# Diffusion layer: Sobel differences moved from VectorE to GpSimd one unit ahead, and the reciprocal root written to the first convolution's PSUM banks

## The diff under test

The three VectorE operations of `sobel` are removed. GpSimd makes the same differences with three additions and subtractions, through a new tile `dif_two`, for unit u+2 in period u; so `sqy` and `sqx` get two buffers. ScalarE's `squares` now stand right behind the first seed and ahead of `norm`, and VectorE's `denominator` ahead of the first `add_up` (it stood behind it). The exponential writes `work_b` in PSUM in place of `rec` in SBUF, and therefore comes after the first convolution's flux has been read from there; VectorE's diffusivities read and write it there.

```diff
@@ ScalarE
+        def first_logarithm(u):
             wait(act, coef, u, 1)
             nc.scalar.activation(flat(rec[:]), flat(den[:]), ACT.Ln, bias=den_bias[:]).then_inc(den_log.sem, 1)
+
+        def first_exponential(u):
             wait(act, den_log, u, 1)
-            nc.scalar.activation(flat(rec[:]), flat(rec[:]), ACT.Exp, bias=root_bias[:], scale=-1.0
+            wait(act, ay_done, u, 1)
+            nc.scalar.activation(flat(work_b[:]), flat(rec[:]), ACT.Exp, bias=root_bias[:], scale=-1.0
                                  ).then_inc(rec_done.sem, 1)
...
             seed(u, 0)
+            if prepares:
+                squares(u + 1, 1 - par)
             if ahead:
                 norm(u + 2, par)
             seed(u, 1)
             if prepares:
-                squares(u + 1)
-                first_reciprocal(u + 1)
+                first_logarithm(u + 1)
                 flux_c(u + 1)
+                first_exponential(u + 1)
@@ GpSimd
+        def sobel(u, par):
+            cells = "p k r w -> p (k r) w"
+            wait(pool, rows_done, u, 3)
+            tt(dif_two[:, :, :, 0:W + 1].rearrange(cells), row_dif[:, :, :, 0:W + 1].rearrange(cells),
+               row_dif[:, :, :, 1:W + 2].rearrange(cells), ALU.add).then_inc(sobel_done.sem, 1)
+
+        def sobel_ends(u, par):
+            cells = "p k r w -> p (k r) w"
+            wait(pool, chan_done, u - 2, 5)
+            wait(pool, side_done, u - 2, 3)
+            wait(pool, coef, u - 2, 6)
+            wait(pool, sobel_done, u, 1)
+            tt(sqy[:, par].rearrange(cells), dif_two[:, :, :, 0:W].rearrange(cells),
+               dif_two[:, :, :, 1:W + 1].rearrange(cells), ALU.add).then_inc(sobel_done.sem, 1)
+            tt(sqx[:, par].rearrange(cells), row_sum[:, :, :, 2:W + 2].rearrange(cells),
+               row_sum[:, :, :, 0:W].rearrange(cells), ALU.subtract).then_inc(sobel_done.sem, 1)
...
             merge_sides(u, 0)
             if ahead:
                 rows(u + 2, par)
+                sobel(u + 2, par)
             merge_sides(u, 1)
+            if ahead:
+                sobel_ends(u + 2, par)
             add_source(u, par, 2)
@@ VectorE
-        def sobel(u):
-            def shifted(t, j):
-                return t[:, :, :, j:j + W].rearrange(cells)
-            wait(dve, rows_done, u, 2)
-            wait(dve, chan_done, u - 1, 5)
-            stt(sqy[:].rearrange(cells), shifted(row_dif, 1), 2.0, shifted(row_dif, 0), ALU.mult, ALU.add
-                ).then_inc(sobel_done.sem, 1)
-            wait(dve, rows_done, u, 3)
-            wait(dve, side_done, u - 1, 3)
-            wait(dve, sobel_done, u, 1)
-            tt(sqy[:].rearrange(cells), sqy[:].rearrange(cells), shifted(row_dif, 2), ALU.add).then_inc(sobel_done.sem, 1)
-            tt(sqx[:].rearrange(cells), shifted(row_sum, 2), shifted(row_sum, 0), ALU.subtract
-               ).then_inc(sobel_done.sem, 1)
...
-        def diffusivities(u):
+        def diffusivities(u, par):
+            qy, qx = flat(sqy[:, par]), flat(sqx[:, par])
             wait(dve, rec_done, u, 1)
-            stt(flat(den[:]), flat(den[:]), -4 * DT * DT, flat(rec[:]), ALU.add, ALU.mult).then_inc(coef.sem, 1)
+            stt(flat(den[:]), flat(den[:]), -4 * DT * DT, flat(work_b[:]), ALU.add, ALU.mult).then_inc(coef.sem, 1)
             wait(dve, coef, u, 2)
-            stt(flat(rec[:]), flat(den[:]), 2 * ROOT, flat(rec[:]), ALU.subtract, ALU.mult).then_inc(coef.sem, 1)
+            stt(flat(work_b[:]), flat(den[:]), 2 * ROOT, flat(work_b[:]), ALU.subtract, ALU.mult).then_inc(coef.sem, 1)
             wait(dve, coef, u, 3)
-            stt(flat(sqx[:]), flat(sqx[:]), 1.0, flat(rec[:]), ALU.add, ALU.mult).then_inc(coef.sem, 1)
-            stt(flat(sqy[:]), flat(sqy[:]), 1.0, flat(rec[:]), ALU.add, ALU.mult).then_inc(coef.sem, 1)
+            stt(qx, qx, 1.0, flat(work_b[:]), ALU.add, ALU.mult).then_inc(coef.sem, 1)
+            stt(qy, qy, 1.0, flat(work_b[:]), ALU.add, ALU.mult).then_inc(coef.sem, 1)
             wait(dve, coef, u, 5)
-            tt(flat(den[:]), flat(sqx[:]), flat(sqy[:]), ALU.add).then_inc(coef.sem, 1)
+            tt(flat(den[:]), qx, qy, ALU.add).then_inc(coef.sem, 1)
...
             side_pair(u, par, 0)
             if prepares:
-                sobel(u + 1)
+                denominator(u + 1, 1 - par)
             add_up(u, 0)
-            if prepares:
-                denominator(u + 1)
```

More of the change, by code:

```diff
@@ L1171, in diffusion_layer @@
     row_dif = sb("row_dif", [P, KC, ROWS, W + 2])
-    sqy = sb("sqy", [P, KC, ROWS, W])
-    sqx = sb("sqx", [P, KC, ROWS, W])
+    dif_two = sb("dif_two", [P, KC, ROWS, W + 2])
+    sqy = sb("sqy", [P, 2, KC, ROWS, W])
+    sqx = sb("sqx", [P, 2, KC, ROWS, W])
     den = sb("den", [P, KC, ROWS, W])
@@ L1345, in seed, with squares @@
             nc.scalar.copy(flat(state(it + 1)), flat(src2[:])).then_inc(seeded.sem, 1)
-        def squares(u):
+        def squares(u, par):
+            qy, qx = flat(sqy[:, par]), flat(sqx[:, par])
             wait(act, sobel_done, u, 2)
-            nc.scalar.activation(flat(sqy[:]), flat(sqy[:]), ACT.Square, scale=0.5).then_inc(squared.sem, 1)
+            nc.scalar.activation(qy, qy, ACT.Square, scale=0.5).then_inc(squared.sem, 1)
             wait(act, sobel_done, u, 3)
-            nc.scalar.activation(flat(sqx[:]), flat(sqx[:]), ACT.Square, scale=0.5).then_inc(squared.sem, 1)
+            nc.scalar.activation(qx, qx, ACT.Square, scale=0.5).then_inc(squared.sem, 1)
             wait(act, squared, u, 2)
             wait(act, dd_done, u - 1, 4)
-            nc.scalar.activation(flat(den[:]), flat(sqx[:]), ACT.Copy, bias=1.0 + 2 * DT).then_inc(den_x.sem, 1)
-        def first_reciprocal(u):
+            nc.scalar.activation(flat(den[:]), qx, ACT.Copy, bias=1.0 + 2 * DT).then_inc(den_x.sem, 1)
+        def first_logarithm(u):
             wait(act, coef, u, 1)
             nc.scalar.activation(flat(rec[:]), flat(den[:]), ACT.Ln, bias=den_bias[:]).then_inc(den_log.sem, 1)
+        def first_exponential(u):
             wait(act, den_log, u, 1)
-            nc.scalar.activation(flat(rec[:]), flat(rec[:]), ACT.Exp, bias=root_bias[:], scale=-1.0
+            wait(act, ay_done, u, 1)
+            nc.scalar.activation(flat(work_b[:]), flat(rec[:]), ACT.Exp, bias=root_bias[:], scale=-1.0
                                  ).then_inc(rec_done.sem, 1)
@@ L1422, in prep @@
             norm(u, par)
-            squares(u)
-            first_reciprocal(u)
+            squares(u, par)
+            first_logarithm(u)
             flux_c(u)
+            first_exponential(u)
             diffusivities(u, par)
@@ L1481, in channel_sums @@
         def channel_sums(u, par):
-            same = c_mid[:, par, SAME]
+            same, qy = c_mid[:, par, SAME], sqy[:, par]
             wait(pool, chan_done, u, 1)
-            tt(same[:, 1], chan[:, 0], sqy[:, 0], ALU.subtract).then_inc(chan_done.sem, 1)
-            tt(same[:, 0], chan[:, 1], sqy[:, 1], ALU.add).then_inc(chan_done.sem, 1)
+            tt(same[:, 1], chan[:, 0], qy[:, 0], ALU.subtract).then_inc(chan_done.sem, 1)
+            tt(same[:, 0], chan[:, 1], qy[:, 1], ALU.add).then_inc(chan_done.sem, 1)
             wait(pool, chan_done, u, 3)
-            tt(chan[:, 1], chan[:, 1], sqy[:, 1], ALU.subtract).then_inc(chan_done.sem, 1)
-            tt(chan[:, 0], chan[:, 0], sqy[:, 0], ALU.add).then_inc(chan_done.sem, 1)
+            tt(chan[:, 1], chan[:, 1], qy[:, 1], ALU.subtract).then_inc(chan_done.sem, 1)
+            tt(chan[:, 0], chan[:, 0], qy[:, 0], ALU.add).then_inc(chan_done.sem, 1)
         def side_factors(u, par):
@@ L1497, in side_factors @@
             wait(pool, side_done, u, 1)
-            tt(flat(c_left[:, par]), flat(c_right[:, par]), flat(sqx[:]), ALU.add).then_inc(side_done.sem, 1)
+            tt(flat(c_left[:, par]), flat(c_right[:, par]), flat(sqx[:, par]), ALU.add).then_inc(side_done.sem, 1)
             wait(pool, side_done, u, 2)
-            tt(flat(c_right[:, par]), flat(c_right[:, par]), flat(sqx[:]), ALU.subtract).then_inc(side_done.sem, 1)
+            tt(flat(c_right[:, par]), flat(c_right[:, par]), flat(sqx[:, par]), ALU.subtract).then_inc(side_done.sem, 1)
         def first_source(u, par):
@@ L1532, in prep @@
             rows(u, par)
+            sobel(u, par)
+            sobel_ends(u, par)
             channel_product(u)
@@ L1538, in prep @@
             rows(u + 1, 1 - par)
+            sobel(u + 1, 1 - par)
+            sobel_ends(u + 1, 1 - par)
         def finish(u):
@@ L1649, in denominator @@
-        def denominator(u):
+        def denominator(u, par):
             wait(dve, den_x, u, 1)
-            stt(flat(den[:]), flat(sqy[:]), 1.0 + 2 * DT, flat(den[:]), ALU.add, ALU.mult).then_inc(coef.sem, 1)
-        def diffusivities(u):
+            stt(flat(den[:]), flat(sqy[:, par]), 1.0 + 2 * DT, flat(den[:]), ALU.add, ALU.mult).then_inc(coef.sem, 1)
+        def diffusivities(u, par):
```

(10 more changed lines are left out.)

## What the kernel has to compute

```python
def _sobel(x):
    xp = jnp.pad(x, ((0, 0), (1, 1), (1, 1), (0, 0)), mode='reflect')
    top, mid, bot = (xp[:, :-2], xp[:, 1:-1], xp[:, 2:])
    gy = bot[:, :, :-2] + 2 * bot[:, :, 1:-1] + bot[:, :, 2:] - (top[:, :, :-2] + 2 * top[:, :, 1:-1] + top[:, :, 2:])
    gx = top[:, :, 2:] + 2 * mid[:, :, 2:] + bot[:, :, 2:] - (top[:, :, :-2] + 2 * mid[:, :, :-2] + bot[:, :, :-2])
    return (gy, gx)
...
g = jax.nn.relu(_bn(_dwconv(h, wg), ...))          # 3x3 depthwise convolutions
g1 = jax.nn.relu(_bn(_dwconv(h, wg1), ...))
gy, gx = _sobel(h)
Dx = 1.0 / (gy * gy / LAM2 + 1.0)
Dy = 1.0 / (gx * gx / LAM2 + 1.0)
ux = 0.5 * (jnp.roll(g, 1, axis=2) - jnp.roll(g, -1, axis=2))
vy = 0.5 * (jnp.roll(g1, 1, axis=3) - jnp.roll(g1, -1, axis=3))
Ax, Ay = (g * DT, g1 * DT)
Bx, By = (Dx * DT, Dy * DT)
E = (ux + vy) * DT
D = 1.0 / (1.0 + 2.0 * Bx + 2.0 * By)
cm_x, cp_x = (-Ax + 2.0 * Bx, Ax + 2.0 * Bx)
cm_y, cp_y = (-Ay + 2.0 * By, Ay + 2.0 * By)
c0 = 1.0 - 2.0 * Bx - 2.0 * By
for _ in range(5):
    prev = h
    h = D * (c0 * h0 - 2.0 * E * h + cm_x * jnp.roll(h, 1, axis=2) + cp_x * jnp.roll(h, -1, axis=2)
             + cm_y * jnp.roll(h, 1, axis=3) + cp_y * jnp.roll(h, -1, axis=3))
    h = h + D * (2.0 * DT) * fsrc
    h0 = prev
return jax.nn.relu(_bn(h, ...))
```

## The kernel as it stood

| | us |
|---|---|
| median of three runs | 24455.0 (24445.91 to 24457.65) |
| profiled execution: its own time | 24447.79 |
| profiled execution: span | 24446.0 |
| busy over the span: DVE / PE / POOL / ACT | 22686.3 / 21464.0 / 19885.0 / 13728.1 |
| mean granted TensorE clock | 0.971 of full speed |
| L1645 `sqy<-sqy,row_dif` on DVE, 126 units from 16200 us on | 397.3 (3153 ns each) |
| same unit's `sqy<-row_dif`, `sqx<-row_sum` on DVE | 153.2 and 152.6 (1216 and 1211 ns each) |

### Profiler output for the unedited kernel

How to read it: one execution, slowest core, us unless ns; L and a number is a source line. 1 busy time by engine, 2 the same in 40 slices (tenths; PEclk the granted TensorE clock), 3 DMA queues, 4 the chain that set the end, 5 groups by cost and what they waited for, 6 DMA issues and landing times. The chain is left out here.

```text
span 24446.0 us, 200601 instructions
## 1 busy us (share of the span) xinstructions
PE 21464.0 (88%) x56604; PEld 9732.6 (40%) x56604; DVE 22686.3 (93%) x19425; ACT 13728.1 (56%) x26642; POOL 19885.0 (81%) x10627
## 2 busy tenths in 40 slices
PE   3888888888888888888888888888889898888988
PEld 1444444444444444444444444433333333333333
DVE  7999999999999999999999999979999999999999
ACT  2666666666666666666666666633433334343343
POOL 3888888888888888888888888867777777777776
PEclk9999999999999999999999999999999999999999
DMA  3222222222222222222222222210000000000000
GB/s 148 83 82 82 82 82 82 83 82 82 82 82 82 84 82 82 81 82 82 82 82 83 83 81 82 83 38 27 27 30 27 30 27 30 27 27 30 27 30 24
DMA packets 474969, 1597.12 MB, mean 65 GB/s; under 512 B 37904, under 2 KB 237968, under 8 KB 338688
## 3 DMA queue, kind: packets, MB, share of 16 engines
q1 hardware_dynamic: 473856, 1584.29, 18.3%
HBM read 1445.74 MB, written 138.41 MB: 65 GB/s over the span
## 5 line engine op out<-in xcount | busy, mean ns | idle before, releaser
L532 POOL TENSOR_TENSOR hc<-hh,c_wide 128x1024 f32<-128x1024 f32 x4096 | 9625.9, 2358 | 1516.3 <-DVE hh L789 1500.2
L789 DVE TENSOR_TENSOR_SCAN hh<-dA_ps,hh 128x1024 f32<-128x1024 f32 x4096 | 9348.1, 2282 | 338.2 <-ACT dA_ps L584 338.2
L877 PE MATMUL y_ps<-hc,ident 128*128 128x512 f32 x13312 | 6427.0, 607 | 0.1
L584 ACT ACTIVATE dA_ps<-delta,decay 128x511 f32<-128x511 f32 x8192 | 5316.5, 681 | 1842.8 <-DVE hh L789 1827.0
L780 DVE TENSOR_TENSOR hh<-du,B_ps 128x1022 f32<-128x1022 f32 x4096 | 4923.0, 1202 | 689.8 <-PE B_ps L864 592.1
L877 PEld LDWEIGHTS y_ps<-hc,ident 128*128 128x128 f32 x13312 | 2589.7, 195 | 2411.6 <-issue 2261.2
L864 PE MATMUL B_ps<-bc,select 96*128 96x512 bf16 x4096 | 1619.4, 395 | 651.3 <-DVE hh L780 643.8
L1519 POOL TENSOR_TENSOR q_mid<-q_mid,src 128x1024 f32<-128x1024 f32 x384 | 907.8, 2364 | 1385.9 <-DVE q_mid L1587 1385.9
L910 PE MATMUL G<-xi,conv_of 128*128 128x512 f32 x4096 | 1947.9, 597 | 99.1 <-ACT z L691 69.2
L1750 PE MATMUL work_a<-sn,taps 128*128 128x508 f32 (+2 forms) x4608 | 2008.6, 588 | 15.7
L1750 PE MATMUL work_b<-sn,taps 128*128 128x508 f32 (+2 forms) x4608 | 2002.4, 587 | 3.4 <-ACT sn L1319 3.4
(11 more groups left out here) (200 smaller groups left out, 35151.2 us busy)
## 6 DMA issues: line engine op xcount, KB each, us to landing
c_wide<-c_dram SPq DMA_DIRECT2D x1024, 1024.0 KB, 4.6
xh<-x_dram SPq DMA_DIRECT2D x240, 384.0 KB, 4.7
stat_x<-in_x SPq DMA_DIRECT2D x32, 2048.0 KB, 8.3
xt<-in_x SPq DMA_DIRECT2D x128, 512.0 KB, 5.8
xr<-in_x SPq DMA_DIRECT2D x128, 512.0 KB, 5.8
x_dram<-x SPq DMA_DIRECT2D x128, 512.0 KB, 6.7
xres<-x_dram SPq DMA_DIRECT2D x128, 512.0 KB, 5.6
out<-ot SPq DMA_DIRECT2D x128, 512.0 KB, 3.2
```

Source lines behind the costliest of these rows:

```text
L532: tt(hc[:, v % HC], hh[:, v % HH], c_wide[:, v // CG % 2, v % CG].unsqueeze(1).broadcast_to([P, MH, T]), ALU.mult).then_inc(hC_done.sem, 1)
L584: last = nc.scalar.activation(dA_ps[:, v % 2, k, 1:T], delta[:, t % 2, m, 1:T], ACT.Exp, scale=decay[:, m, n:n + 1])
L789: nc.vector.tensor_tensor_scan(states, dA_ps[:, v % 2].rearrange("p k t -> p (k t)"), states, 0.0, ALU.mult, ALU.add).then_inc(scan_done.s ...
L877: last = nc.tensor.matmul(y_ps[:, k], ident[:], hc[:, v % HC, k], start=(n == 0), stop=(n == N - 1))
```

## Expected

VectorE was taken to set the pace in a unit's first two steps: 5.58 plus 1.05 us saved, less 2.2 us for waits, gives 4.4 us, times 127 about 560 us. Forecast 23895 us, 8 times in 10 between 23700 and 24130.

## Measured

Change in run time: -2.3%.

The changed kernel takes 23884.67 us in the median of four runs (23879.22 to 23893.04); the kernel before, run beside it, takes 24454.43 us. The ratio is 0.9768, 95% interval 0.9751 to 0.9785: 570 us or 2.3% less, by 127 units 4.49 us a unit. The prediction was 23895 us, 4.4 us a unit.

The account below looks back on a forecast made before the run.

Parts of the forecast that it names:

- What VectorE is rid of: First two steps of a unit: 5.58 us of Sobel operations leave VectorE, 1.05 us more from one diffusivity; 6.6 us in all.
- What does not come through: Deduction of 2.2 us a unit for new waits of VectorE's operations, leaving 4.4 us.
- the denominator might wait for GpSimd: VectorE's denominator still reads two SBUF tiles, so it may wait 0.5 to 2.5 us for a GpSimd operation.
- ScalarE's exponential: It now follows the first convolution's end, about when VectorE wants it; no size of its own within the 2.2 us.
- the last sum of the diffusivities: It still reads two SBUF tiles, so it may wait 0.5 to 2.5 us for a GpSimd operation.
- The bound by TensorE's waits: TensorE's two waits for VectorE's products, 1.69 and 4.96 us, cap the gain at 6.65 us a unit.
- The other side: Fuller GpSimd delivers second merge and sources late, exponential waits: 5 us a unit more, about 24530 us; slower given 0.04.
- the clock as a large part of the gain: Rival for the kernel before with TensorE's wait filled: 100 us or more faster, under 24350 us; no chance given.

## Review

### Why the prediction was right in its sum and where its steps missed

**The main cause.** The kernel is 570 us faster because VectorE no longer makes the three Sobel operations in the first of a unit's five steps, where the others had been waiting for it: that step is 4.47 us shorter (15.01 to 10.54), and the whole unit 4.47 us (64.85 to 60.38), which by 127 units is 568 us. (A unit is four image rows; its steps are the five iterations.) It needs the other half of the change to come out: with the Sobel operations on GpSimd but the root kept in SBUF, the kernel took 24450 us, just what it took before, as the second step lost the same 4.47 us. There VectorE's diffusivities, with two SBUF inputs each, and GpSimd's merge and Sobel operations took turns: three of the five took 2.80 to 3.25 us, where 1.2 us is their usual length. The root in PSUM without the Sobel move brought nothing measurable either (24435 us). The gain belongs to the pair.

**What VectorE is rid of: right.** The prediction took 5.58 us of Sobel operations, and 1.05 us for the first of the five diffusivity operations, which it read as waiting for GpSimd. That one came down from 2.27 to 1.22 us with the root in PSUM.

**What does not come through: the size was right, in part by luck.** The prediction took off 2.2 us a unit for new waits as one round sum; 6.63 - 4.47 = 2.16 us were lost, but half of it in a place that it had not named. In the first step 1.11 of the 5.58 us are missing. The prediction said that the denominator might wait for GpSimd; it never did (1.21 to 1.23 us in all 128 units). The reverse happened: it comes first, GpSimd's merge takes 3.27 us instead of 2.35, and VectorE's adding up waits 0.82 us for the merge, besides 0.27 us for TensorE, in one unit looked at (1.13 us together in the mean). So the step that failed is this one: the lock between the two engines costs the first step through GpSimd's delayed merge, not through VectorE's denominator. In the second step the 1.05 us are used up by ScalarE's exponential, for which VectorE waits 0.5 us in that unit (0.36 us in the mean of all), and by the last sum of the diffusivities, the one operation left with two SBUF inputs, 2.14 us in the mean instead of 1.23. Both of these had been named. With GpSimd's two last Sobel operations held back into its idle time the sum was down to 1.23 us and the kernel at 23706 us, 179 us faster still.

**The bound by TensorE's waits: right as a bound, but it left out the clock.** The prediction took TensorE's two waits for VectorE's products in a unit, 6.65 us, as the most that could be won, with TensorE's own work unchanged. The one in the second step is gone, and the one in the third is down from 4.91 to 3.00 us. But the time of the work behind the wait is not constant: in the kernel before, TensorE ran the matmuls behind it at a granted clock of 0.58, and in the changed kernel at 1.00, in one unit of each; before, 81 of 84 units had slow matmuls there (the first pair over 1.4 us instead of 1.1), and now 40 of 91. In the kernel before this was worth 115 us, as four throw-away matmuls a unit in that wait showed (24342 us). In the changed kernel it gave little, by an estimate from the steps, since no run fills the wait there: the fourth step, where it shows, is 0.37 us shorter and the fifth 0.10 longer, some 34 us of the 570. The changed kernel's own units agree: the 40 with slow matmuls take 60.60 us and the others 60.21, and with about half of the units freed of them that is 0.2 us a unit. The prediction had no term for this small gain: without it 2.43 us would have been lost instead of the 2.2 that it allowed.

**The other side did not come.** The way to a slower kernel was a GpSimd so full that it delivers the second step's merge late. Its new operations were put at 2.4 us each and took 1.90 us; it is busy 5043 of 6000 us, 51 of 60 a unit, and in one unit looked at the second step's merge is ready at 20040.4 us for an adding up at 20046.3.

**What the experiments' own expectations got wrong.** The root alone was expected to bring 130 us, and brought 12 us, within the noise; with TensorE's wait filled it brought 125 us against the kernel before with the same filling. So VectorE's saved microsecond had been eaten by TensorE's clock, which stayed low for longer behind a wait of 3.83 us (granted clock 0.50 over the next 4.8 us) than behind one of 4.96 us in the kernel before (0.58 over the next 4.1 us). Why it did is not settled here: no run varies the wait alone. The kernel before with the wait filled was expected at 24405 to 24450 us and took 24342 us, under the 24350 us that were to speak for the clock as a large part of the gain: the slow matmuls' effect on the fourth step had been put too low. GpSimd's held-back operations were expected to bring 90 to 115 us and brought 179: the clock's part, 0.3 us a unit in the fourth and fifth steps, had been left out, and the shorter wait for the exponential too. Putting the denominator back behind the first adding up was expected to cost 100 to 125 us and cost 18 us, no difference beyond the interval, since the second step gave back 1.09 of the 1.17 us.

### What to carry to other kernels

Before work is moved from VectorE to GpSimd, list the VectorE operations that will run beside it and have two SBUF inputs: each can wait for a whole GpSimd operation, and with four more of them, three of which waited, this kernel lost 4.5 us a unit, all that the move had won. Put one of their inputs in PSUM where a bank is free, or hold GpSimd's work until they are through. When an engine's wait shrinks, look at the speed of the instructions behind it as well as at the wait: a part of a change that measures nothing by itself can be worth its full price once that is repaired.

### What the runs showed of the hardware

- VectorE with two SBUF inputs and GpSimd exclude each other and, both busy, take turns operation by operation. With the Sobel operations on GpSimd and the root in SBUF, GpSimd's additions and subtractions of 1024 columns grew from 1.90 to 2.87 us, and VectorE's operations from 1.22 to between 2.80 and 3.25 us; with one input in PSUM VectorE's stayed at 1.21 to 1.23 us beside the same GpSimd work.
- Which one waits is a matter of which comes first: the denominator, 0.16 us ahead of the merge, was never delayed and made the merge 3.27 us long. Placed behind the first adding up it started 1.4 us behind GpSimd's `row_two` and took 2.20 us itself, in the mean.
- The length of TensorE's wait tells how likely its clock is low behind it, but not how long it stays low. The terms meant are those of the third step, four pairs of matmuls, called slow where the first pair took over 1.4 us instead of 1.1. In the changed kernel they were slow behind 10 of 60 waits between 2.5 and 2.8 us and behind 28 of 29 between 3.3 and 4.2 us. Where they were slow, the four pairs took 5.25 us in the mean behind 4.93 us (the kernel before) and also behind 7.39 us (the Sobel operations on GpSimd, the root in SBUF), but 6.22 us behind 3.77 us (the root alone in PSUM).
- The same wait was followed by either clock level. Behind 2.60 us the granted clock was 1.00 in the changed kernel. Behind 2.63 us it was 0.55, over 3.2 us of the second step, in the kernel before with four added matmuls in the third step's wait. (In these rows the granted clock stands behind the five busy times.) The Trainium skill, "TensorE: Matmul & The Clock Gate", section "Part 1: The HAM clock gate (the "warmup" mystery)", says that the array's clock is gated by how busy the engine has been, with the lower level as the default. The trace agrees in so far as the four added matmuls left none of 86 units with slow terms in the third step.

```profile
20050.00:20053.50 3.50, 3.46 (x8) 1.63 (x9) 3.47 (x6) 0.25 (x2) 3.50 (x2) 1.00 0.03 7
```

```profile
20007.78:20011.00 3.22, 3.22 (x4) 1.43 (x5) 3.22 (x4) 3.21 (x6) 1.89 (x1) 0.55 0.00 0
```
